# A graph network of four layers: one register load a slot in the second attention pass, and transfers issued from other stages

**Profiler page.** The page is one execution under the profiler, slowest core; times in us unless marked ns, Lnnn a source line. Parts: engine busy times, 40 slices in busy tenths (PEclk is TensorE's granted clock), DMA queues, the critical chain, the costliest instruction groups (busy, mean ns, idle before and its releaser), DMA issues. The chain is left out here.

```text
span 2761.8 us, 46161 instructions
## 1 busy us (share of the span) xinstructions
PE 2094.7 (76%) x7871; PEld 1340.8 (49%) x7871; DVE 1644.1 (60%) x3864; ACT 866.3 (31%) x2411; POOL 1100.4 (40%) x1198
## 2 busy tenths in 40 slices
PE   2797777776997999986677777567664269977996
PEld 1343334433445777775555555455553135534553
DVE  4324998988227777776466666644446355545555
ACT  0122443443221111111488787533331111000001
POOL 0002777776106777771477777433331010000000
PEclk9899999999998999998899999755555689998998
DMA  3234555554337887882576666422221202221211
GB/s 119 87 134 167 172 172 167 171 172 145 130 144 240 238 245 238 237 240 79 161 196 194 193 187 193 134 76 75 76 77 46 51 15 60 52 65 35 60 45 37
DMA packets 301332, 367.62 MB, mean 133 GB/s; under 512 B 75147, under 2 KB 246995, under 8 KB 295296
## 3 DMA queue, kind: packets, MB, share of 16 engines
q1 hardware_dynamic: 181152, 166.13, 19.6%
q0 software_dynamic: 47952, 131.00, 16.7%
q10 hardware_dynamic: 71968, 67.71, 7.5%
HBM read 252.06 MB, written 113.34 MB: 132 GB/s over the span
## 5 line engine op out<-in xcount | busy, mean ns | idle before, releaser
L684 POOL DMA_INDIRECT ring<-table,tile_index x666 | 639.3, 960 | 593.2 <-POOLq L1490 390.9
L733 PE MATMUL ps<-ring,onehot 128*128 x1488 | 420.9, 406 | 101.8 <-SPq L712 55.1
L775 ACT ACTIVATE code_hot<-iota_s,count_code 128x321 bf16<-128x321 f32 x492 | 248.3, 556 | 588.3 <-DVE counts L799 332.1
L684 POOL DMA_INDIRECT ring<-kv_table,tile_index x333 | 315.0, 946 | 178.4 <-issue 86.8
L733 PEld LDWEIGHTS ps<-ring,onehot 128*128 128x128 f32 x1488 | 266.7, 196 | 200.9 <-issue 168.0
L1558 PE MATMUL ps<-w_rel,rel_tt 128*128 128x512 f32 (+1 forms) x720 | 302.0, 575 | 0.3 <-DVE rel_tt L1576 0.2
L1362 PE MATMUL ps<-kve,onehot 128*128 128x132 f32 x744 | 224.8, 458 | 98.1 <-issue 85.0
L799 DVE SCALAR_TENSOR_TENSOR counts<-counts,count_keep,ps 128x321 uint16<-128x321 uint16 x492 | 268.3, 545 | 16.6 <-issue 0.6
L758 DVE TENSOR_TENSOR sums<-ps,sums 128x257 f32 (+1 forms) x372 | 206.6, 556 | 111.2 <-PE ps L738 90.7
L1362 PEld LDWEIGHTS ps<-kve,onehot 128*128 128x128 f32 x744 | 174.0, 323 | 148.9 <-issue 93.8
L1717 DVE TENSOR_TENSOR sums<-count_in 128x512 f32<-128x512 uint16 x200 | 222.1, 1124 | 30.5 <-PE ps L1663 29.3
(11 more groups left out here) (252 smaller groups left out, 2784.7 us busy)
## 6 DMA issues: line engine op xcount, KB each, us to landing
features<-in_edge_attrs SPq DMA_DIRECT2D x166, 256.0 KB
table<-ring SPq DMA_DIRECT2D x40, 1024.0 KB, 3.8
count_store<-counts ACTq DMA_DIRECT2D x123, 321.0 KB
count_in<-count_store SPq DMA_DIRECT2D x320, 80.2 KB, 1.9
ring<-ve_store SPq DMA_DIRECT2D x93, 256.0 KB
ve_store<-kve ACTq DMA_DIRECT2D x46, 512.0 KB
ring<-table,tile_index POOLq DMA_INDIRECT x666
radial<-in_edge_attrs SPq DMA_DIRECT2D x166, 64.0 KB
```

Source lines behind the costliest of these rows:

```text
L684: pool.indirect_dma_start(ring[:, t % (2 * PRING), 0:table.shape[1]], None, table, bass.IndirectOffsetOnAxis(ap=tile_index[:, column, t:t ...
L733: ins = pe.matmul(ps[:, s % BANKS, 0:width], onehot[:, 2 * s % RING + j, :], ring[:, at, 0:width].rearrange("p o c -> p (o c)"), start=j = ...
L775: act.activation(code_hot[:, k % 8, :], iota_s[:, 0:ASTEP], ACT.Sigmoid, bias=count_code[:, k:k + 1], scale=SHARP).then_inc(a_hot_ready, 1)
```

**Timings so far.**

| what | before |
|---|---|
| time, median of 3 (lowest to highest) | 2764.47 us (2764.09 to 2766.19) |
| the profiled execution: its time / its span | 2763.54 us / 2761.8 us |
| busy: PE, DVE, ACT, POOL | 76%, 60%, 31%, 40% |
| mean granted TensorE clock, share of full speed | 0.879 |
| `unsorted` flag written at / the copy of the records issued at | 7.53 us / 18.20 us |
| first `ve_store` load of pass two issued at / last addition of pass two begins at | 1768.26 us / 2112.07 us |

**Reference program.**

```python
# N = 2500 nodes, E = 42500 edges sorted by dst, D = 256, 8 edge types, all float32
h = relu(layernorm(x)); x = x + rgcn(h)     # two layers: sum over edges of (h @ W[type])[src], + h @ W_self + b
h = relu(layernorm(x)); x = x + attention(h)
h = relu(layernorm(x)); x = x + sage(h)     # two layers: mean over edges of h[src] @ W_l + b + h @ W_r
h = relu(layernorm(x)); x = x + (h + leaky_relu(segment_sum(edge_attr_256, dst) @ W1.T + b1) @ W2.T + b2)

def attention(h):                           # 4 heads of 32
    ee = edge_attr_64 @ W_edge.T; m = h @ W_n2m.T
    q, k, v = m @ Wq.T + bq, m @ Wk.T + bk, m @ Wv.T + bv
    e = ee @ We.T
    alpha = sum_c(q[dst] * (k[src] + e)) / sqrt(32)
    p = exp(alpha - segment_max(alpha, dst)[dst])
    out = segment_sum((v[src] + e) * p, dst) / segment_sum(p, dst)
    x_r = m @ Wskip.T + bskip
    beta = sigmoid(concat([out, x_r, out - x_r]) @ Wbeta.T)
    return (beta * x_r + (1 - beta) * out) @ W_m2n.T
```

**Change tried.** It has four parts. In pass two, VectorE's multiplication (`weigh`) takes p from ScalarE's copy beside the message, at a fixed address, and no longer through a register; the register with the block's number is read one addition ahead, and bounds on some register reads go. The tile view of the records (`rt`) is loaded at the start from the input; the copy of the records through DRAM stays only for unsorted edges, the wait for `x` moves behind the slot tables, and the stores of the walls move into the first norm. Count chunk 1 is issued in `att_out` instead of in the stage before it, chunk 6 in the second `average` instead of the first, and the weights of `att_out` are loaded a stage earlier. The bias `l2_b2` is added to `x` by GpSimd in the third norm, in five pieces that follow ScalarE, instead of during the first `average`, and the reciprocal of the degrees is taken in that norm.

```diff
@@ -212,6 +212,7 @@
     breaks_store = dram("breaks_store", (4, TGROUPS * GT, P))
 
     breaks_stored = sem("breaks_stored")
+    x_loaded, rt_loaded = sem("in_x_loaded"), sem("in_rt_loaded")
     chain = Chain(nc.vector, sem("vector_chain"))
 
     tile_got = [sem(f"tile_got{j}") for j in range(GSEMS)]
@@ -246,8 +247,7 @@
             block_f = sb("block_f", [P, COLS + 1], F32, ctx)
             breaks = sb("breaks", [P, COLS], F32, ctx)
             count = sb("count", [P, 1], F32, ctx)
-            loaded, filled, iotas, x_cleared, x_loaded = (
-                sem(f"in_{n}") for n in ("loaded", "filled", "iotas", "x_cleared", "x_loaded"))
+            loaded, filled, iotas, x_cleared = (sem(f"in_{n}") for n in ("loaded", "filled", "iotas", "x_cleared"))
             counted, total = sem("breaks_counted"), sem("breaks_total")
             with nc.Block() as block:
 
@@ -256,12 +256,13 @@
                     sp.dma_start(rec_p[:, :, :].rearrange("p t c -> p (t c)"),
                                  a["records"][0:EP, :].rearrange("(p t) c -> p (t c)", p=P)).then_inc(loaded, 16)
                     sp.dma_start(first_next[:, :], a["records"][COLS:EP + 1:COLS, :]).then_inc(loaded, 16)
+                    sp.dma_start(rt[:, :, :, :].rearrange("q c p f -> q c (p f)"),
+                                 a["records"][0:EP, :].rearrange("(c q p) f -> q c (p f)", c=CH, q=TQ)).then_inc(rt_loaded, 16)
                     sp.wait_ge(x_cleared, 1)
                     sp.dma_start(x[:, 0:NB - 1, :], a["x"][0:(NB - 1) * P, :].rearrange("(b p) f -> p b f", p=P)).then_inc(x_loaded, 16)
                     sp.dma_start(x[0:LAST, NB - 1, :], a["x"][(NB - 1) * P:N, :]).then_inc(x_loaded, 16)
                     sp.dma_start(biases[:, :, :].rearrange("p k c -> p (k c)"), a["biases"].to_broadcast([P, len(BIASES) * D])).then_inc(x_loaded, 16)
                     load_weights(sp, w_rel, a["l0_w1"])
-                    sp.wait_ge(x_loaded, 48)
 
                 @block.gpsimd
                 def _(pool):
@@ -313,8 +314,8 @@
             cur = sb("cur", [P, RB], I32, ctx)
             attr = scratch(spare_s, P, RB, DR + D)
             rec = sb("rec", [P, RB, 4], I32, ctx)
-            copied, tri_ready, totals_ready, prefix_ready, prefix_taken, places_ready, rec_staged, tick = (
-                sem(f"sort_{n}") for n in ("copied", "tri", "totals", "prefix", "taken", "places", "staged", "tick"))
+            tri_ready, totals_ready, prefix_ready, prefix_taken, places_ready, rec_staged, tick = (
+                sem(f"sort_{n}") for n in ("tri", "totals", "prefix", "taken", "places", "staged", "tick"))
             bucket_chunks = [(b0, min(b0 + 512, BUCKETS)) for b0 in range(0, BUCKETS, 512)]
             attr_loaded = [sem(f"sort_attr{j}") for j in range(RB)]
             rec_out = [sem(f"sort_rec_out{j}") for j in range(RB)]
@@ -329,10 +330,6 @@
                 @block.sync
                 def _(sp):
                     flag = is_unsorted(sp)
-                    with sp.If(flag < 1):
-                        sp.dma_start(records.rearrange("(p t) c -> p (t c)", p=P),
-                                     a["records"][0:EP, :].rearrange("(p t) c -> p (t c)", p=P)).then_inc(copied, 16)
-                        sp.wait_ge(copied, 16)
                     with sp.If(flag > 0):
                         columns = a["edge_attrs"].rearrange("(p t) f -> p t f", p=P)
                         for j in range(RB):
@@ -437,7 +434,6 @@
 
 
         with ExitStack() as ctx:
-            rt = sb("rt", [TQ, CH, P, 4], I32, ctx)
             spare_h, spare_s, spare_sums, spare_more = [h, 0], [s, 0], [sums[:, 0, :, :], 0], [sums[:, 1, :, :], 0]
             first = sb("first", [TQ, 2, CH], I32, ctx)
             half = sb("half", [TQ, 3, CH], I32, ctx)
@@ -464,19 +460,21 @@
             breaks = scratch(spare_more, TQ, CH, P)
             walls = scratch(spare_more, TQ, 4 * CH, P)
             whole = scratch(spare_more, P, 2, TILES)
-            loaded, table_ready, product_ready, walls_ready = (sem(f"slots_{n}") for n in ("loaded", "table", "product", "walls"))
+            loaded, table_ready, product_ready = (sem(f"slots_{n}") for n in ("loaded", "table", "product"))
             PAIR_BEGUN, FIELDS, PAIR_PICK, A_BEGUN, A_PICK, UPTO = range(1, 7)
             PAIRS_OF, ENDPOINTS, TURNED, PAIR_PICKED, A_TILES, A_PICKED, ENDS = 1, 2, 4, 5, 6, 7, 8
             with nc.Block() as block:
 
                 @block.sync
                 def _(sp):
-                    sp.dma_start(rt[:, :, :, :].rearrange("q c p f -> q c (p f)"),
-                                 records.rearrange("(c q p) f -> q c (p f)", c=CH, q=TQ)).then_inc(loaded, 16)
-                    sp.wait_ge(walls_ready, 1)
-                    for k in range(4):
-                        sp.dma_start(breaks_store[k, 0:TILES, :].rearrange("(c q) e -> q c e", c=CH), walls[:, k * CH:(k + 1) * CH, :]).then_inc(breaks_stored, 16)
-                        sp.dma_start(breaks_store[k, TILES:, :], ident[0:TGROUPS * GT - TILES, :]).then_inc(breaks_stored, 16)
+                    flag = sp.value_load(unsorted[0:1, 0:1], min_val=0, max_val=1)
+                    sp.wait_ge(rt_loaded, 16)
+                    with sp.If(flag > 0):
+                        sp.dma_start(rt[:, :, :, :].rearrange("q c p f -> q c (p f)"),
+                                     records.rearrange("(c q p) f -> q c (p f)", c=CH, q=TQ)).then_inc(rt_loaded, 16)
+                        sp.wait_ge(rt_loaded, 32)
+                    sp.sem_inc(loaded, 1)
+                    sp.wait_ge(x_loaded, 48)
 
                 @block.tensor
                 def _(pe):
@@ -520,7 +518,7 @@
                     c = chain
                     c.step(v.tensor_copy(half[:, 2, :], iota_t[0:TQ, :]))
                     c.step(v.tensor_scalar(hundred[:, :], iota_t[:, 0:1], float(P), None, ALU.add))
-                    v.wait_ge(loaded, 16)
+                    v.wait_ge(loaded, 1)
                     c.step(v.tensor_scalar(first[:, 0, :], rt[:, :, 0, 0], LOG_P, None, ALU.logical_shift_right))
                     c.link(v.tensor_scalar(first[:, 1, :], rt[:, :, 0, 0], LOG_AW, None, ALU.logical_shift_right))
                     c.step(v.tensor_scalar(half[:, 0, :], half[:, 2, :], 1, None, ALU.logical_shift_right))
@@ -597,9 +595,6 @@
                     c.step(v.tensor_scalar(walls[:, 2 * CH:3 * CH, :], breaks[:, :, :], NEG, None, ALU.mult))
                     for k in range(CH):
                         c.step(v.tensor_scalar(walls[:, 3 * CH + k, :], breaks[:, k, :], breaks[:, k, P - 1:], -NEG, ALU.subtract, ALU.mult))
-                    c.after()
-                    v.sem_inc(walls_ready, 1)
-
                     c.step(v.memset(tile_walls[:, :, :], NEG))
                     c.link(v.tensor_copy(whole[0:HEADS, 0, :], ps[0:HEADS, 3, 0:TILES]))
                     c.link(v.tensor_tensor(whole[0:HEADS, 1, :], ps[0:HEADS, 2, 0:TILES], whole[0:HEADS, 0, :], ALU.is_equal))
@@ -616,6 +611,12 @@
                     c.step(v.tensor_scalar(window_slot[:, :], ps[0:1, 7, 0:WINDOWS], -1.0, None, ALU.add))
 
 
+        def store_walls(sp):
+            for k in range(4):
+                sp.dma_start(breaks_store[k, 0:TILES, :].rearrange("(c q) e -> q c e", c=CH), walls[:, k * CH:(k + 1) * CH, :]).then_inc(breaks_stored, 16)
+                sp.dma_start(breaks_store[k, TILES:, :], ident[0:TGROUPS * GT - TILES, :]).then_inc(breaks_stored, 16)
+        return store_walls
+
     var_ready, std_ready, scale_ready = sem("var_ready"), sem("std_ready"), sem("scale_ready")
     norms = [0]
     stats = sb("stats", [P, NB, 6])
@@ -626,7 +627,7 @@
 
         return act.activation(dest, x[:, b, :].rearrange("p o c -> p (o c)"), ACT.Relu, bias=small[:, 3, b], scale=small[:, 2, b])
 
-    def layernorm(name, write=True, measured=False, meanwhile=None, outputs=None):
+    def layernorm(name, write=True, measured=False, meanwhile=None, outputs=None, follow=None):
 
 
         with ExitStack() as ctx:
@@ -670,6 +671,17 @@
                     @block.sync
                     def _(sp):
                         outputs(sp)
+
+                if follow is not None:
+                    @block.gpsimd
+                    def _(pool):
+                        FOUR = 4
+                        for b in range(0, NB, FOUR):
+                            pool.wait_ge(normed, norm_tiles[0] - NB + b + FOUR)
+                            pool.tensor_tensor(x[:, b:b + FOUR, :], x[:, b:b + FOUR, :],
+                                               bias[follow].unsqueeze(1).to_broadcast([P, FOUR, D]), ALU.add).then_inc(pool_added, 1)
+                        pool_adds[0] += NB // FOUR
+                        pool.wait_ge(pool_added, pool_adds[0])
 
 
     def gather_rows(pool, table, column):
@@ -988,6 +1000,7 @@
 
                 @block.vector
                 def _(v):
+                    v.wait_ge(breaks_stored, 128)
```

(69 more changed lines are left out.)

**Predicted.** Pass two was taken as bound by VectorE's instruction stream. Gains of 102 + 32 + 25 + 23 + 4 - 2 = 184 us gave 2580 us, between 2535 and 2640, faster with 0.97.

**Outcome.** Change in run time: -7.9%.

| | time, us | ratio to before (95% interval) |
|---|---|---|
| before | 2765.33 (2764.09 to 2772.33) | |
| after | 2547.39 (2546.86 to 2547.96) | 0.9207 (0.9191 to 0.9223) |

A forecast was written before the change was run, and what follows sets the result against it.

The forecast's parts named there:

- the largest term: Pass two: 186 slots at 0.55 us less each, 102 us (0.40 would be 74, 0.70 would be 130).
- two smaller terms: Start: 23 us from loading the records directly, about 4 from the walls' stores; first average: 25 us from chunk 6 leaving.
- The step that was mis-sized: Pass two: idle before the addition vanishes, that before the multiplication shrinks by a third or so; 1.1 to 1.2 us a slot.
- the next limit: Pass two: after VectorE's instruction stream, TensorE at its lower clock would limit a slot at 1.22 us.
- the chunk that moved under the output projection: Count transfers: half of SyncE's 70.13 us, 35 us, moves under the somewhat shorter output projection; counted as 32 us gained.
- the chunk that left the first average: First average: SyncE ends at 2495.3, VectorE at 2470.0; chunk 6 fits under the second average's first chunk, 25 us gained.
- a loss of 2 us: Third norm: GpSimd's additions trail it, the block they replace gives some back; 2 us lost.
- the direct load of the records: Start: VectorE gets the records at 13 us instead of 35.6, 23 us gained.
- 4 for the stores of the walls: Start: the stores of the walls, now beside the norm, give about 4 us more, an estimate.
- The step that failed: Start: with the direct load VectorE would have the records at 13 us instead of 35.6, 23 us less.
- The other side: Slower case: multiplication chained behind ScalarE's copy costs 93 us; with trailing additions and count transfers only moving their wait, about 2830 us.
- A chain through ScalarE's copy that would close every slot: Pass two: multiplication behind ScalarE's copy chained with TensorE, some 2.2 us a slot, costing 93 us; slower overall with 0.02.

**Why the prediction was right, and where its sizes were off.**

The direction and the main mechanisms held. The time of 2547.4 us lies 33 us below the 2580 foretold, near the lower end of its range, because the largest term was too small. The misses of two smaller terms, 12 us too much for the start and 10 us too little for the first average, cancelled by luck.

**Main cause.** Pass two lost 131.7 of the 216.0 us, because VectorE no longer reads a register for its multiplication. In its stream a register read with bounds costs 0.66 us a slot where no work hides it: with the block's number read twice instead of once, both times with bounds, pass two grew from 201.3 us (in one execution) to 323.4 over 186 slots. In the trace with two reads a load takes 0.30 us and the two instructions of its bounds 0.21 us, so the bounds are a good part of the price. With the multiplication alone put back to its register and former waits the kernel took 2692.5 us and pass two 356.6, 143.9 more than after. Such a read shows as VectorE's idle time put down to "issue". The DMA: Bandwidth & Descriptors page of the Trainium skill, section "Latency and other measured facts", gives `tensor_load` a floor of about 600 ns. The trace differs from it: the load alone took 0.30 us on VectorE (median of the 372 there), and only with its bounds is it 0.61 us to the next one.

**The step that was mis-sized.** The prediction let the idle time of 0.98 us a slot fall by 0.55 us: all of the 0.41 us before the addition and about a third of the 0.57 before the multiplication. It fell by 0.71 us, to 0.13 before the addition and 0.14 before the multiplication. Before, each of the two stretches held a load of 0.30 us and its bounds, which began with the operation ahead and outlasted it. The one read that is left is spread over both: its load of 0.30 us runs beside the addition, also 0.30 us, and the instructions that work out its address run beside the multiplication of 0.42 us. The slot went from 1.71 to 1.00 us, and 186 times 0.71 is 132 us, not 102. The prediction also saw TensorE's product of 1.22 us at its lower clock as the next limit. The granted clock rose from 0.50 to 1.00 within some 30 us of pass two, the product took 0.69 us, and the limit did not come. The clock is a follower here: the kernel before took 1.70 us a slot at either level.

**Parts of that change that gained nothing.** With the block's number read right before its addition the kernel took 2548.35 us against 2547.39: reading ahead gave nothing. Dropping the bounds in pass two cost time: with them back the kernel took 2534.65 us in one execution, and pass two 11.5 us less. Without bounds four address instructions, one of 0.19 us, stand behind the addition's wait; with bounds the one of 0.19 us follows the load, partly beside the addition, and a single one of 0.06 us is left behind the wait. On SyncE, which only issues, dropping them did help: 0.81 us from issue to issue of a count transfer instead of 1.09.

**Count transfers.** Foretold were 32 us from the chunk that moved under the output projection and 25 us from the chunk that left the first average. The first gave 38.5: with cheaper issues the chunk that stayed ends before VectorE's last operation, so that the whole wait of 41 us went, and only 4.6 us stuck out behind the projection. SyncE's tail after the first average, 25.4 us, went as foretold. But that stage gained 34.9 us; the other 9.5 us come from something that was not in the sum. GpSimd's addition of the bias, 10.96 us, had run beside VectorE's first four subtractions, which took 14.81 us and now take 3.98. The prediction counted the move of this addition as a loss of 2 us; the norm lost 2.9, and the average gained 9.5. The SBUF — State Buffer page of the Trainium skill, section "Who interferes with whom", says that a VectorE instruction with two inputs in SBUF contends with a GpSimd instruction that reads SBUF, and that the ports they share are locked exclusively. The trace agrees, with one subtraction of 11.86 us beside the addition of 10.96. That this part alone gives the 9.5 us was read from the traces and not run apart.

**The start.** 23 us for the direct load of the records and 4 for the stores of the walls were foretold, 15.1 came. The step that failed is that VectorE would have the records at 13 us; it had them at 23.6, because SyncE's program, which lets it go on, was held up. The load of 111 partitions moved 63 GB/s on 17.3% of 16 engines where it ran alone, in the kernel before; put ahead of `x`, it held SyncE on an issue of `x` for 14.09 us, so that the wait for `x` turned into a stalled issue. In two loads, of 96 and 15 partitions, that issue took 6.13 us, VectorE began at 13.64 us, and the kernel took 2535.94 us. The same DMA page of the Trainium skill, section "Why a DMA increments its semaphore by 16 and not by 1", says that a transfer runs on the largest number of engines up to 16 that divides the slowest dimension of both its sides. By that rule it would be 3 engines for 111 partitions, 16 for 96 and 15 for 15; the 2.8 of the trace agree with the first, and no run here shows the other two. The stores of the walls gave 6.8 us where they had ended the slot tables, and took 2.6 back behind the norm, as SyncE was still issuing: 4.2 us, as foretold.

**The other side.** A chain through ScalarE's copy that would close every slot did not appear: VectorE's waits for the copy are 5.3 us in all over 170 us of pass two in the trace.

**What to carry to other kernels.**

Where an engine's rows say "issue" between short instructions, count the register reads in its stream: here one that no work hid cost 0.66 us on VectorE with its bounds, nearly the 0.72 us of work in the slot, and taking a value from a fixed address where another engine had already put it removed one outright. Look at how many engines carry a transfer: the load of 111 partitions ran on 2.8 of 16, and ahead of others it stalled the queue that issued them. Before a small operation is moved to an idle engine, look at what the other engines do beside it, and read bounds off the built stream: here they were a cost on one engine and a saving on another.

**What was not expected of the hardware.**

Beside GpSimd's addition one VectorE instruction took 11.86 us instead of 1.06. Bounds on a register that an address is made of made pass two 11.5 us faster. A register load took 0.30 us on VectorE, and its bounds another 0.21. TensorE's granted clock was 0.50 over nearly all of pass two in the kernel before (slots of 1.71 us), with the block's number read twice (1.59) and with the multiplication by register (1.78). In the first two it stood higher for a short stretch at the start (0.67 from 1790 to 1800 us, 0.62 from 1776 to 1790 us) and fell back. It was 1.00 from 1786 us on in the changed kernel and with bounds back (slots of 1.00 and 0.94 us).
